# Forget gates in two planes, and four VectorE sums handed to accumulating transfers

### What does this kernel compute?

```python
n = ln_c(x)                                   # over the 128 channels
f = sigmoid(n @ Wf + bf + 2); i = sigmoid(n @ Wi + bi)
delta = 0.1 * softplus(n @ Wd + bd)
inp = delta * i * (B * n)                     # B: complex, per pixel and channel
A = A * 0.95 * sigmoid(|A|) / |A|
h = 0
for _ in range(16):                           # f acts on real and imaginary part apart
    h_r, h_i = f_r * (A_r*h_r - A_i*h_i) + inp_r, f_i * (A_r*h_i + A_i*h_r) + inp_i
x = x + h                                     # then a second layer on the tokens of x
```

### Which lines change?

The forget gates are stored as two planes (real, imaginary). ScalarE writes the real plane a second time, into `FSUM`, and a transfer adds the imaginary plane to it, in place of GpSimd's addition. Three VectorE sums become accumulating transfers too: softplus (`SP += RL`), `e1` (`HS1 += DT1`) and `n2` (`KK += NN`). So that these are additions, `coef[3]` and with it DT1 change sign; `b2e1` and `dk1` take up the constant and the sign. `K1` gets a buffer of its own. The second pair of `inp` comes after the first half of the A products, the second pair of `fah` after `dk2`. On TensorE the gram sums move to the start of the next row, and the gate units, transposes and sums of `bx` and `ah` are mixed in another order; on ScalarE gate units come between the squares.

```diff
-    (["b_straight"], [ALL]), (["b_cross"], [ALL]), (["softplus"], [0, 1]), (["gain"], [0, 1]),
-    (["inp"], [0, 1]), (["inp"], [2, 3]), (["a_straight", "a_cross"], [0]), (["a_straight", "a_cross"], [1]),
-    (["trace2"], [ALL]), (["fah"], [0, 1]), (["e1"], [ALL]), (["trace4"], [ALL]), (["e2"], [ALL]), (["n4"], [ALL]), (["fah"], [2, 3]),
-    (["b4"], [ALL]), (["k2", "b4e2", "dk2", "b2"], [ALL]), (["n2"], [ALL]), (["k1", "b2e1", "dk1", "b1"], [ALL]),
+    (["b_straight"], [ALL]), (["b_cross"], [ALL]), (["gain"], [0, 1]),
+    (["inp"], [0, 1]), (["a_straight", "a_cross"], [0]), (["inp"], [2, 3]), (["a_straight", "a_cross"], [1]),
+    (["trace2"], [ALL]), (["fah"], [0, 1]), (["trace4"], [ALL]), (["e2"], [ALL]), (["n4"], [ALL]), 
+    (["b4"], [ALL]), (["k2"], [ALL]), (["dk2"], [ALL]), (["fah"], [2, 3]), (["b4e2"], [ALL]), (["b2"], [ALL]), (["k1", "b2e1", "dk1", "b1"], [ALL]),
...
-            FGS = [sb(f"forget{i}", [P, NB, C]) for i in range(2)]
+            FGS = [sb(f"forget{i}", [P, 2, NB, H]) for i in range(2)]
...
                     # TensorE, one row
+                    if from_row(r, 2):
+                        add_gram(r - 1)
                     if has_chain(r):
                         bx(0)
-                        bx(1)
+                        if not has_next(r):
+                            bx(1)
...
-                            if g == 2 and has_chain(r):
-                                bx(2)
-                                bx(3)
+                            if g < 3 and has_chain(r):
+                                bx(g + 1)
...
-                    gates(0, 3)
+                    gates(0, 4)
                     if has_chain(r):
                         ah(0)
                         ah(1)
-                    gates(3, 4)
+                    gates(4, 6)
                     if has_chain(r):
                         ah(2)
                         ah(3)
-                    if has_last(r):
-                        add_gram(0)
-                        add_gram(1)
-                    gates(4, UNITS)
+                    gates(6, UNITS)
                     if has_chain(r):
                         n1()
...
                     # GpSimd, one row
+                    if has_chain(r):
+                        pool.wait_ge(soft_log, 2 * (r + 1))
+                        pool.sem_inc(pool_step, 1)
+                        nc.gpsimd.dma_start(SP[:, :, :], RL[:, :, :], accum_op=ALU.add).then_inc(soft_ready, 16)
-                    forget_pair(FPROD, ALU.mult, forget_prod)
-                    forget_pair(FSUM, ALU.add, forget_sum)
+                    forget_prods()
...
+                        nc.gpsimd.dma_start(HS1[:, :, :], DT1[:, :, :], accum_op=ALU.add).then_inc(e1_ready, 16)
+                    if has_chain(r):
+                        pool.wait_ge(chain, chain_at(r, "dk2", ALL))
+                        pool.sem_inc(pool_step, 1)
+                        nc.gpsimd.dma_start(KK[:, :, :], NN[:, :, :], accum_op=ALU.add).then_inc(n2_ready, 16)
+                    forget_sums()
...
                     # ScalarE, one row
+                                nc.scalar.activation(four(FSUM, g), sums[:, :, 0:H], ACT.Sigmoid).then_inc(forget_half, 1)
...
                     if has_chain(r):
+                        act.wait_ge(chain, chain_at(r, "inp", 3))
+                    gates(0, 3)
+                    if has_chain(r):
                         square("trace2_sq", TR4, TR2, "trace2")
                         square("trace2_half_sq", HS2, TR2, "trace2", 0.5)
                         square("det4", DT4, DT2, "trace2")
+                    gates(3, 6)
+                    if has_chain(r):
+                        square("trace4_half_sq", HS4, TR4, "trace4", 0.5)
...
                         lnx(0)
-                    if has_chain(r):
-                        square("trace4_half_sq", HS4, TR4, "trace4", 0.5)
-                    if has_last(r):
                         lnx(HB)
-                    gates(0, UNITS)
+                    gates(6, UNITS)
...
                     # VectorE, one row
-                        at("softplus", lambda h: TT(full(SP, h), full(SP, h), full(RL, h), A))
...
-                        at("e1", lambda h: STT(HS1[:, :, :], HS1[:, :, :], -0.25, DT1[:, :, :], A, S), square="trace1_half_sq")
...
-                    at("n2", lambda h: TT(KK[:, :, :], KK[:, :, :], NN[:, :, :], A), needs="dk2")
...
-                    at("b2e1", lambda h: TT(HS2[:, :, :], HS2[:, :, :], HS1[:, :, :], M))
-                    at("dk1", lambda h: TT(K1[:, :, :], K1[:, :, :], DT1[:, :, :], M), needs="k1")
+                    v.wait_ge(e1_ready, 16 * (r + 1))
+                    at("b2e1", lambda h: STT(HS2[:, :, :], HS1[:, :, :], -0.25, HS2[:, :, :], A, M))
+                    at("dk1", lambda h: STT(K1[:, :, :], K1[:, :, :], -1.0, DT1[:, :, :], M, M), needs="k1")
+                    v.wait_ge(n2_ready, 16 * (r + 1))
                     at("b1", lambda h: STT(HS2[:, :, :], HS2[:, :, :], 1.0, KK[:, :, :], A, S), needs="b2e1")
```

More of the change, by code:

```diff
@@ L99, in metaformer @@
                                             "trace4", "half2", "det4", "half4", "n_coef")]
-            KK, K1, AC = DT4, FSUM, TR4
+            KK, AC = DT4, TR4
+            K1 = sb("k1_coef", [P, NB, H])
             stats1 = sb("stats_x", [P, NB, 6])
@@ L143, in metaformer @@
             forget_prod = sem("forget_prod")
+            forget_half = sem("forget_half")
             forget_sum = sem("forget_sum")
             traces = sem("traces")
+            n2_ready = sem("n2_ready")
+            e1_ready = sem("e1_ready")
             coef_step = sem("coef_step")
@@ L152, in metaformer @@
             soft_exp = sem("soft_exp")
+            soft_log = sem("soft_log")
             soft_ready = sem("soft_ready")
@@ L294, in n1 @@
                     def n1():
-                        for src in (KK, K1):
+                        for src in (K1, KK):
                             if src is K1:
@@ L299, in n1, with add_gram @@
                             else:
-                                pe.wait_ge(chain, chain_at(r, "n2", ALL))
+                                pe.wait_ge(n2_ready, 16 * (r + 1))
                             for h in range(2):
                                 last = nc.tensor.matmul(psA[h][:, :, :].rearrange("p a b -> p (a b)"), ident[:, :],
-                                                        src[:, h * HB:(h + 1) * HB, :].rearrange("p b c -> p (b c)"), start=src is KK, stop=src is not KK)
-                                if src is not KK:
+                                                        src[:, h * HB:(h + 1) * HB, :].rearrange("p b c -> p (b c)"), start=src is K1, stop=src is not K1)
+                                if src is not K1:
                                     last.then_inc(n_sums, 1)
-                    def add_gram(half):
-                        pe.wait_ge(lnx_ready, 2 * (r - 1) + half + 1)
-                        for b in range(half * HB, (half + 1) * HB):
+                    def add_gram(nth, last_one=False):
+                        pe.wait_ge(lnx_ready, 2 * nth)
+                        for b in range(NB):
                             last = nc.tensor.matmul(psM[:, 0:C + 1], LNX[:, b, 0:C], LNX[:, b, 0:C + 1], start=False,
-                                                    stop=fixed(r) and r == ROWS and b == NB - 1)
+                                                    stop=last_one and b == NB - 1)
                         last.then_inc(gram_added, 1)
@@ L351, in row @@
                         ah(1)
-                    gates(3, 4)
+                    gates(4, 6)
                     if has_chain(r):
                         ah(2)
-                    if has_chain(r):
                         ah(3)
-                    if has_last(r):
-                        add_gram(0)
-                        add_gram(1)
-                    gates(4, UNITS)
+                    gates(6, UNITS)
                     if has_chain(r):
                         n1()
+                    if fixed(r) and r == ROWS:
+                        add_gram(ROWS, last_one=True)
                 rows(pe, row)
@@ L375, in cf, with forget_prods @@
                         return q[:, k, :].unsqueeze(1).broadcast_to([P, NB, H])
-                    def forget_pair(dst, op, done):
+                    def forget_prods():
                         if not has_chain(r):
@@ L383, in forget_pair, with forget_sums @@
                             pool.wait_ge(chain, chain_at(r - 1, "scalar_part", 1))
-                        if dst is FSUM and from_row(r, 1):
-                            pool.wait_ge(n_sums, 2 * r)
-                        TT(dst[:, :, :], FG[:, :, 0:H], FG[:, :, H:C], op).then_inc(done, 1)
+                        TT(FPROD[:, :, :], FG[:, 0, :, :], FG[:, 1, :, :], ALU.mult).then_inc(forget_prod, 1)
+                    def forget_sums():
+                        if not has_next(r):
```

(69 more changed lines are left out.)

### What does the profiler show before the change?

How to read it: one execution, slowest core, us unless ns; L and a number is a source line. 1 busy time by engine, 2 the same in 40 slices (tenths; PEclk the granted TensorE clock), 3 DMA queues, 4 the chain that set the end, 5 groups by cost and what they waited for, 6 DMA issues and landing times. The chain is left out here.

```text
span 9108.2 us, 120049 instructions
## 1 busy us (share of the span) xinstructions
PE 6361.5 (70%) x32270; PEld 4552.2 (50%) x32270; DVE 7453.1 (82%) x14951; ACT 5824.4 (64%) x11508; POOL 2125.5 (23%) x1157
## 2 busy tenths in 40 slices
PE   6666666666666666666666666666666666999998
PEld 4444444444444444444444444444444444888887
DVE  7888888888888888888888888888888885666664
ACT  6666666666666666666666666666666664555554
POOL 2222222222222222222222222222222221000000
PEclk8888888888888888888888888888888887999999
DMA  2233333322333323333332233333323333888887
GB/s 69 69 73 74 71 76 76 71 71 71 72 75 76 76 68 73 73 71 76 76 72 71 71 74 73 76 76 70 73 71 71 76 76 85 199 197 200 200 196 163
DMA packets 975066, 830.66 MB, mean 91 GB/s; under 512 B 76368, under 2 KB 892496, under 8 KB 958032
## 3 DMA queue, kind: packets, MB, share of 16 engines
q1 hardware_dynamic: 900688, 554.81, 22.6%
q0 software_dynamic: 73728, 268.47, 15.6%
HBM read 284.13 MB, written 270.53 MB: 61 GB/s over the span
## 5 line engine op out<-in xcount | busy, mean ns | idle before, releaser
L270 PE MATMUL ps_add<-prod_a,ident 128*128 128x512 f32 x2048 | 1272.9, 708 | 1869.8 <-DVE prod_b L694 1763.6
L270 PEld LDWEIGHTS ps_add<-prod_a,ident 128*128 128x128 f32 x2048 | 405.3, 220 | 2273.4 <-DVE prod_b L694 1731.3
L325 PEld LDWEIGHTS ps_gate<-gate_w,xn_t 128*128 128x128 f32 x12288 | 1483.1, 200 | 62.3 <-issue 62.3
L325 PE MATMUL ps_gate<-gate_w,xn_t 128*128 128x128 f32 x12288 | 1496.3, 282 | 0.7 <-ACT forget L446 0.7
L270 PE MATMUL ps_add<-prod_b,ident 128*128 128x512 f32 x2048 | 1170.6, 656 | 0.0
L484 ACT ACTIVATE xn<-x_row,nmr_x,rstd_x 128x128 f32<-128x128 f32 x2048 | 827.3, 482 | 211.9 <-DVE prod_b L694 211.9
L311 PE MATMUL ps_gram<-ln_x 128*128 128x129 f32 x4096 | 610.9, 310 | 485.4 <-ACT ln_x L492 485.4
L393 POOL DMA_DIRECT2D x_row<-prod_a x256 | 228.4, 894 | 2990.0 <-DVE prod_a L780 2958.9
L311 PEld LDWEIGHTS ps_gram<-ln_x 128*128 128x128 f32 x4096 | 553.0, 216 | 615.9 <-ACT ln_x L492 615.9
L492 ACT ACTIVATE ln_x<-x_row,nmr_x,rstd_x 128x128 f32<-128x128 f32 x2048 | 812.2, 479 | 17.6 <-DVE nmr_x L650 17.6
L1122 ACT ACTIVATE y_t<-ps_z,vec 128x256 f32<-128x256 f32 x1056 | 500.4, 474 | 456.8 <-PE ps_z L1056 456.8
(11 more groups left out here) (150 smaller groups left out, 14328.1 us busy)
## 6 DMA issues: line engine op xcount, KB each, us to landing
x_block<-x_dram SPq DMA_DIRECT2D x264, 512.0 KB, 5.8
x_row<-in_x_dram SPq DMA_DIRECT2D x256, 512.0 KB, 5.3
x_row<-prod_a POOLq DMA_DIRECT2D x256, 512.0 KB, 4.9
x_row<-inp_vec POOLq DMA_DIRECT2D x256, 512.0 KB, 5.8
x_dram<-x_row SPq DMA_DIRECT2D x128, 1024.0 KB, 3.9
out_dram<-out_half SPq DMA_DIRECT2D x1024, 128.0 KB, 3.1
dft_row<-in_dft_dram SPq DMA_DIRECT2D x128, 64.0 KB, 5.1
norm_block<-norm_dram SPq DMA_DIRECT2D x132, 16.0 KB, 3.9
```

Source lines behind the costliest of these rows:

```text
L270: last = nc.tensor.matmul(psA[bank][:, :, :], ident[:, :], four(t, g), start=t is terms[0], stop=t is terms[-1])
L325: last = nc.tensor.matmul(psG[:, u % 4, b * C:(b + 1) * C], XNT[:, 4 * g + b, :], wg[:, k * C:(k + 1) * C], start=True, stop=True)
```

### How fast was the old version?

| | before |
|---|---|
| time, median of 3 runs | 9108.88 us (9104.12 to 9110.72) |
| profiled execution: its own time, its span | 9110.45 us, 9108.2 us |
| VectorE busy | 7453.1 us (82%) |
| TensorE busy | 6361.5 us (70%), mean granted clock 0.866 |
| ScalarE busy | 5824.4 us (64%) |
| GpSimd busy | 2125.5 us (23%) |
| software DMA queue | 268.47 MB, 15.6% of 16 engines' span |
| hardware DMA queue | 554.81 MB, 22.6% |

### Did it help?

The edit saved 10.4% of the run time.

The changed kernel takes 8161.39 us (median of 3 runs, 8158.15 to 8166.31) against 9108.88 us: 947 us less, a ratio of 0.8961 with a 95% interval of 0.8941 to 0.8982.

What follows compares the result with a forecast made beforehand. VectorE was taken to set the row stage's time. Moved sums 4.5 us plus closed waiting 3 minus new waiting 2 gave 5.5 us per row, 128 times, about 705 us: 8400 us, range 8190 to 8650.

Steps and rivals of the forecast that it cites:

- e1: VectorE's row: one of four 1024-element sums taken from VectorE, at a pitch of 1.14 us, within the 4.5 us a row.
- four more sigmoids on ScalarE: ScalarE's row work: four extra sigmoids per row, counted against the gain within the 2 us of new waiting.
- The sums leave VectorE, 4.5 us a row, all of it on its own line: VectorE's row: softplus pair, e1 and n2, four 1024-element steps at 1.14 us, go; about 4.5 us a row gained.
- three short places: VectorE's idle time per row: 2.92 and 1.02 us before the last two inp products, 2.75 us before the scalar product.
- The reordering closes 3 us of the waiting for the bx sums: Before the inp products: A products between them and earlier bx sums close most of 3.94 us, about 3 us a row.
- 2 us of new waiting before fah, b4 or the scalar product: VectorE's row: extra sigmoids and first ah sums behind a fourth gate unit cost 2 us a row.
- The new transfers have the time: Software queue: n2's transfer has some 7 us for 4.9, softplus about 10 us for perhaps 8, so they seem to fit.
- The feared 8 to 9 us of waiting for the queue: Other side: softplus, n2 and rows of x land late, 8 to 9 us against 7.5 gained; about 9250 us; slower 0.05.

### Why was the prediction right in direction and too small?

**What made the kernel faster.** Mainly the new order of the engines' work. With none of the four sums handed to transfers, the new order alone took the kernel to 0.9434 of its time (about 515 us less). With the forget sum handed over as well it went to 0.9171 (about 240 us more), with the three VectorE sums too to 0.8961 (191 us more), 947 us in all. The transfers alone, in the old order, gave 0.9926 (about 67 us): what they are worth depends on the order. The prediction named the forget sum's transfer only as a cost, four more sigmoids on ScalarE.

**"The sums leave VectorE, 4.5 us a row, all of it on its own line": a reason that failed.** The work left as forecast: VectorE was busy 548 us less over 128 rows, 4.3 us a row. But that all of it counts was concluded from VectorE being idle in three short places only; those waits were taken as fixed lengths, though what ends them does not come earlier when VectorE is done earlier. A row goes from `b_cross`, VectorE's last B product, over TensorE's and ScalarE's sums, transposes and gates back to VectorE. In the old order those other engines came last twice a row, so VectorE, sooner done, waited longer: with the transfers in the old order its busy time fell by 623 us and its main waits within the rows grew from 960 to 1457 us. In the new order, putting the three VectorE sums back cost 191 us, 1.5 us a row instead of 4.5. That the forecast's 4.5 us came out as 4.3 in the sum below is owed to the order, and does not bear the reason out.

**"The reordering closes 3 us of the waiting for the bx sums": right mechanism, somewhat too large.** The bx sums are those sums of B products on TensorE that VectorE's `inp` products read. The wait for them fell by 2.1 us a row (474.3 to 205.8 us over the run). The reason given was half right: TensorE doing its bx sums between the transposes brought nearly all of it. With that and VectorE's A products put back the kernel took 0.9476; with only VectorE's A products moved back behind the `inp` products, 0.8982, which the measurement hardly tells from the changed kernel's 0.8961. TensorE's part was not put back alone.

**"2 us of new waiting before fah, b4 or the scalar product": the step that failed, with the wrong sign.** Where 2 us a row were to be lost, 1.3 us were gained, and this is where the 239 us between 8400 and 8161 lie. There is a new wait before `fah` (the forget gate times TensorE's sums of A products), 0.9 us a row, but the one before the scalar product (scalar part times `inp`, the last step of a row) fell by 2.3 us (485.5 to 193.2 us) where it was expected to grow. ScalarE got four more sigmoids, yet six of its twelve gate units moved into a stretch of the row where it had been idle for 3.97 us waiting for VectorE's trace, and out of the tail that the scalar product waits for. Before, ScalarE made the coefficient for that product without waiting for TensorE in all but 4 of 256 cases, so its own tail came last; in the changed kernel it waited for TensorE's sums in 247. With the gates, gram sums and squares put back in their old places the kernel took 0.9278, about 289 us more, and the waits for TensorE fell back to 4. Per row: 4.3 us of work, 2.1 and 2.3 us of waits closed, 0.9 us opened, about 7.7 us; smaller idle times take some 0.3 us of it back, which leaves the measured 947 / 128 = 7.4 us. The forecast had 4.5 + 3 - 2 = 5.5.

**"The new transfers have the time": right.** In the changed kernel the softplus transfer lands 7.1 us after its issue and the one for `n2` (a sum late in the polynomial) 5.2 us after its own, and VectorE waits for them in a handful of rows only. That depends on the order: with all of it put back the transfer for n2 took 7.4 us and VectorE waited 2.1 us a row for it; with only the gates, gram sums and squares put back, and the `fah` pair still between its issue and its use, it took 7.4 us too and VectorE waited 1.1 us. Why it takes longer there was not followed up. The feared 8 to 9 us of waiting for the queue did not come, although its bytes grew from 268 to 604 MB.

### What carries over to other kernels?

When the busiest engine still waits a few times per round, find for each wait which engine came last and from which step of the busy engine that work began; taking work off the busy engine ahead of such a wait can do little more than make the wait longer (here 623 us of work off, 67 us gained). Move the other engines' work first, out of the stretch that the wait hangs on and into their own idle stretches, and then take work away; test the two parts separately, since what they bring alone does not add up (here 515 and 67 us alone, 947 together). A change of order should be priced over the whole round: closing or opening one wait can move time to the next handover.

### What did the runs show of the hardware?

A 16-element VectorE instruction can cost as much as a large one while GpSimd computes. In the changed kernel the subtraction took 1.29 us, where a 1024-element step takes 1.2. There, VectorE and GpSimd at the start of a row:

```profile
3146.22 3.19 DVE L705 BATCH_NORM_STATS2 stats_x<-x_row 128x6 f32<-128x128 f32 x16
3149.44 1.29 DVE L665 TENSOR_TENSOR mean_dif<-stats_x 128x16 f32<-128x16 f32 x1
3150.66 0.17 DVE L666 TENSOR_TENSOR square_sum<-stats_x 128x16 f32<-128x16 f32 x1
```

```profile
3148.02 2.67 POOL L389 TENSOR_TENSOR forget_prod<-forget 128x1024 f32<-128x1024 f32 x1
```

The subtraction ends at 3150.73, GpSimd's product at 3150.69; the next instruction of the same size takes 0.17 us, and the statistics, which read one tile, run beside the product undisturbed. With the order alone and the forget sum made by a transfer, GpSimd was done earlier and the subtraction took 179 ns on average; with the sum back on GpSimd it took 789 ns. In the changed kernel, where the product stands behind the issue of the softplus transfer, it is 773 ns, some 1.2 us a row more than 179 ns. The place of that issue does not settle it: with the same transfer ahead of the product, but all or part of the old order back, the subtraction took 403 to 589 ns. What the kernel would gain without this delay no run shows.

The Trainium skill, page "SBUF — State Buffer", section "Who interferes with whom", says that a VectorE instruction with two inputs in SBUF contends with a GpSimd instruction that reads SBUF, through a read port that the two share, and that the later one blocks until the first has ended. The trace agrees, by the two ends 0.04 us apart.

TensorE's granted clock was 0.50 (1.2 GHz) in the first 3.5 us of the bx sums of the changed kernel, after 7.83 us of idleness, and 1.00 (2.4 GHz) from 3109.6 on; before the change it was 0.50 for the 5 us from 3121.95, after 13.79 us of idleness. The same pair of matmuls took 2.08 us at the lower level and 1.02 us at the higher. So a shorter idle time ahead of the bx sums went with a shorter slow stretch, which may be a part of the 3.1 us that they end sooner; no run took it apart.
